# Weighted sums of an attention in fp32 instead of split f16, and rope terms summed by VectorE

### What does this kernel compute?

```python
q = _apply_rope_subspace(q, DR)
k = _apply_rope_subspace(k, DR)
scale = 1.0 / np.sqrt(DH).astype(np.float32)
scores = jnp.einsum('bhqd,bhkd->bhqk', q, k) * scale
...
attn = jax.nn.softmax(scores, axis=-1)
out = jnp.einsum('bhqk,bhkd->bhqd', attn, v)
```

### Which lines change?

All 512 steps take one exponential per tile, to fp32 (`probs_whole`, five slots), and one fp32 matmul per tile and 128 queries, with an fp32 copy of the values (`v_whole`). The split path stays in the code but no step uses it. For rope, VectorE writes the cosine term to SBUF, multiplies the sine term in place in its PSUM bank, and adds the two; GpSimd keeps only the rope low half.

```diff
-SLOTS = 5
-WIDE = 3
+SLOTS = 1
+WIDE = 1
...
+WHOLES = 5
+WHOLE_STEPS = range(STEPS)
...
-                work = [(math.floor(rope_at(*rope)) + 1.5, "add", r) for r, rope in enumerate(ropes)]
-                work += [(math.floor(rope_at(*rope)) + 3.5, "rope_low", r) for r, rope in enumerate(ropes)]
-                work += [(n + 1, "low", n) for n in range(ALL) if not by_vector(n)]
...
+                work = [(math.floor(rope_at(*rope)) + 3.5, "rope", r) for r, rope in enumerate(ropes)]
+                work += [(n + 1, "low", n) for n in range(ALL) if not whole(n)]
...
+                def whole_exponentials(n):
+                    m = whole_steps(n)
+                    if m >= WHOLES:
+                        act.wait_ge(probs_used, wholes[m - WHOLES] + 1)
+                    for i in range(2):
+                        tile = 2 * n + i
+                        act.wait_ge(scores_ready, tile + 1)
+                        act.activation(probs_whole[:, m % WHOLES, i], scores[tile % SCORES][:], ACT.Exp,
                                        scale=float(DH0) ** -0.5).then_inc(probs_ready, 1)
...
-                        table = keep["sin"] if part else keep["cos"]
-                        dve.tensor_tensor(term[r % 2][part][:], bank, table[:, c * CH:(c + 1) * CH], ALU.mult
-                                          ).then_inc(aux_free, 1)
+                        cols = slice(c * CH, (c + 1) * CH)
+                        if part == 0:
+                            dve.tensor_tensor(term[r % 2][:], bank, keep["cos"][:, cols], ALU.mult
+                                              ).then_inc(aux_free, 1)
+                        else:
+                            dve.tensor_tensor(bank, bank, keep["sin"][:, cols], ALU.mult).then_inc(rope_turned, 1)
+                            if r >= ROPED:
+                                dve.wait_ge(lo_ready, r - ROPED + 1)
+                            dve.wait_ge(aux_free, unit_no["rope", (of, h, c, 0)] + 1)
+                            dve.wait_ge(rope_turned, r + 1)
+                            dve.tensor_tensor(roped[r % ROPED][:], bank, term[r % 2][:], ALU.add
+                                              ).then_inc(aux_free, 1)
...
+                        dve.tensor_copy(v_whole[h % 2][:, tiles, 0:DH0], rows)
                         dve.tensor_copy(v[h % 2][:, tiles, 0:DH0], rows).then_inc(v_own, 1)
...
+                        if whole(n):
+                            ins = pe.matmul(out, probs_whole[:, m, i, queries], v_whole[h % 2][:, kt, :], start=first,
+                                            stop=last, skip_group_check=True)
+                            continue
```

More of the change, by code:

```diff
@@ L181, in _ @@
                     dve.memset(keep["v"][m][:, :, DH0:DH0 + 1], 1.0)
+                    dve.memset(keep["v_whole"][m][:, :, DH0:DH0 + 1], 1.0)
                 dve.wait_ge(x_in, 16)
@@ L258, with whole, whole_steps, split_steps @@
 QRING = 4
[L259 to L274, removed]
+WHOLES = 5
+WHOLE_STEPS = range(STEPS)
+def whole(n):
+    return n % STEPS in WHOLE_STEPS
+def whole_steps(n):
+    return sum(whole(i) for i in range(n))
+def split_steps(n):
+    return sum(not whole(i) for i in range(n))
 def rope_at(kind, h, c):
@@ L317, in heads @@
         kb = keep["k_b"]
-        v = keep["v"]
+        v, v_whole = keep["v"], keep["v_whole"]
         probs = sb("probs", [P, WIDE, 2, CH], F32)
         probs_hi = sb("probs_hi", [P, SLOTS, 2, CH], F16)
+        probs_whole = sb("probs_whole", [P, WHOLES, 2, CH], F32)
         probs_lo = sb("probs_lo", [P, SLOTS, 2, CH], F16)
-        term = [[sb(f"rope_term{i}{j}", [P, CH], F32) for j in range(2)] for i in range(2)]
+        term = [sb(f"rope_term{i}", [P, CH], F32) for i in range(2)]
         roped = [sb(f"roped{i}", [P, CH], F32) for i in range(ROPED)]
@@ L331, in heads @@
         aux = [ps(f"aux{i}", [P, CH], F32) for i in range(AUX)]
[L332 to L336, removed]
+        (aux_full, aux_free, rope_turned, hi_ready, lo_ready, shift_ready, scores_ready, probs_ready, low_ready,
+         probs_used, inv_ready, norm_ready, v_own) = (
+            sem(n) for n in ("aux_full", "aux_free", "rope_turned", "hi_ready", "lo_ready", "shift_ready",
+                             "scores_ready", "probs_ready", "low_ready", "probs_used", "inv_ready", "norm_ready",
+                             "v_own"))
         ident, ident16 = keep["ident"], keep["ident16"]
@@ L343, in heads @@
         rope_no = {r: n for n, r in enumerate(ropes)}
+        wholes = [n for n in range(ALL) if whole(n)]
         def chunk(kind, h, c):
@@ L352, in _ @@
             def _(pool):
[L353 to L359, removed]
                 def rope_low(r):
@@ L369, in low_half @@
                 def low_half(n):
-                    slot, wide = n % SLOTS, pool_steps(n) % WIDE
+                    slot, wide = n % SLOTS, split_steps(n) % WIDE
                     pool.wait_ge(probs_ready, 2 * n + 2)
                     pool.tensor_tensor(probs_lo[:, slot], probs[:, wide], probs_hi[:, slot], ALU.subtract
-                                       ).then_inc(pool_low, 1)
-                work = [(math.floor(rope_at(*rope)) + 1.5, "add", r) for r, rope in enumerate(ropes)]
-                work += [(math.floor(rope_at(*rope)) + 3.5, "rope_low", r) for r, rope in enumerate(ropes)]
-                work += [(n + 1, "low", n) for n in range(ALL) if not by_vector(n)]
+                                       ).then_inc(low_ready, 1)
+                work = [(math.floor(rope_at(*rope)) + 3.5, "rope", r) for r, rope in enumerate(ropes)]
+                work += [(n + 1, "low", n) for n in range(ALL) if not whole(n)]
                 for _, kind, n in sorted(work):
-                    if kind == "add":
-                        rope_add(n)
-                    elif kind == "rope_low":
+                    if kind == "rope":
                         rope_low(n)
@@ L390, in high_halves @@
                     a, b, cols = chunk(kind, h, c)
-                    act.wait_ge(rope_sum, r + 1)
+                    act.wait_ge(aux_free, unit_no["rope", (kind, h, c, 1)] + 1)
                     if kind == "k":
@@ L396, in exponentials @@
                 def exponentials(n):
-                    slot, wide = n % SLOTS, pool_steps(n) % WIDE
+                    slot, wide = n % SLOTS, split_steps(n) % WIDE
                     if n >= SLOTS:
                         act.wait_ge(probs_used, n - SLOTS + 1)
-                    if not by_vector(n) and pool_steps(n) >= WIDE:
-                        act.wait_ge(pool_low, pool_steps(n) - WIDE + 1)
+                    if split_steps(n) >= WIDE:
+                        act.wait_ge(low_ready, split_steps(n) - WIDE + 1)
                     for i in range(2):
@@ L406, in exponentials @@
                         act.activation(probs_hi[:, slot, i], bank, ACT.Exp, scale=float(DH0) ** -0.5)
-                        act.activation(bank if by_vector(n) else probs[:, wide, i], bank, ACT.Exp,
+                        act.activation(probs[:, wide, i], bank, ACT.Exp, scale=float(DH0) ** -0.5
+                                       ).then_inc(probs_ready, 1)
+                def whole_exponentials(n):
[6 more added lines that the diff above has]
+                        act.activation(probs_whole[:, m % WHOLES, i], scores[tile % SCORES][:], ACT.Exp,
                                        scale=float(DH0) ** -0.5).then_inc(probs_ready, 1)
@@ L412, in _ @@
                 for _, kind, n in sorted(work):
-                    if kind == "exp":
+                    if kind == "exp" and whole(n):
+                        whole_exponentials(n)
+                    elif kind == "exp":
                         exponentials(n)
@@ L429, in empty @@
                         r = rope_no[of, h, c]
-                        if r >= 2:
-                            dve.wait_ge(rope_sum, r - 1)
-                        table = keep["sin"] if part else keep["cos"]
-                        dve.tensor_tensor(term[r % 2][part][:], bank, table[:, c * CH:(c + 1) * CH], ALU.mult
-                                          ).then_inc(aux_free, 1)
+                        cols = slice(c * CH, (c + 1) * CH)
[10 more added lines that the diff above has]
+                                              ).then_inc(aux_free, 1)
                     elif kind == "v":
@@ L474, in normalise @@
                                       ).then_inc(norm_ready, 1)
[L476 to L480, removed]
-                dve.wait_ge(keep["rope_in"], 2 * 16)
[L483 to L488, removed]
+                dve.wait_ge(keep["rope_in"], 2 * 16)
+                for _, kind, arg in units:
+                    if kind == "norm":
                         normalise(arg)
@@ L549, in score @@
                     if tile >= SCORES:
[L550 to L554, removed]
+                        pe.wait_ge(probs_ready, tile - SCORES + 1)
                     key = 2 * (n % KPAIR) + i
```

(19 more changed lines are left out.)

### Where does the old version spend its time?

How to read it: one execution, slowest core, us unless ns; L and a number is a source line. 1 busy time by engine, 2 the same in 40 slices (tenths; PEclk the granted TensorE clock), 3 DMA queues, 4 the chain that set the end, 5 groups by cost and what they waited for, 6 DMA issues and landing times. The chain is left out here.

```text
span 3047.0 us, 57597 instructions
## 1 busy us (share of the span) xinstructions
PE 2220.4 (73%) x22908; PEld 1302.9 (43%) x22908; DVE 1764.1 (58%) x3370; ACT 1753.7 (58%) x3518; POOL 1976.5 (65%) x1374
## 2 busy tenths in 40 slices
PE   3899899999999899999698416555556555545587
PEld 1456565555556565556464102223223222222244
DVE  8777777777777777775696835334343333334113
ACT  2688888888888888889365404334334333333252
POOL 4899999999999999999362371434344333333400
PEclk9999999999999999999798756666666667675578
DMA  3000000000000000000001110000000000000001
GB/s 113 2 2 2 2 2 2 2 2 2 2 2 2 2 2 2 2 2 2 17 25 36 32 26 16 14 14 15 14 14 14 14 14 15 14 14 14 14 1 33
DMA packets 37189, 39.58 MB, mean 13 GB/s; under 512 B 16240, under 2 KB 25664, under 8 KB 36160
## 3 DMA queue, kind: packets, MB, share of 16 engines
q0 software_dynamic: 16384, 16.81, 2.9%
q1 hardware_dynamic: 20544, 19.15, 2.0%
HBM read 34.35 MB, written 1.57 MB: 12 GB/s over the span
## 5 line engine op out<-in xcount | busy, mean ns | idle before, releaser
L372 POOL TENSOR_TENSOR probs_lo<-probs,probs_hi 128x1024 f16<-128x1024 f32 x512 | 1080.2, 2134 | 7.4 <-ACT probs L407 7.3
L1344 POOL DMA_INDIRECT far<-key_table,placeT x512 | 491.9, 961 | 759.6 <-PE a_ctx L1567 478.3
L447 DVE TENSOR_REDUCE part_max<-aux 128x1 f32<-128x512 f32 x1024 | 697.1, 689 | 244.9 <-PE aux L522 242.4
L406 ACT ACTIVATE probs_hi<-scores 128x512 f16<-128x512 f32 x1024 | 624.8, 610 | 164.2 <-PE scores L559 131.2
L407 ACT ACTIVATE probs<-scores 128x512 f32<-128x512 f32 x1024 | 630.7, 616 | 0.0
L577 PE MATMUL acc<-v,probs_hi 128*128 128x65 f16 x4096 | 450.4, 193 | 2.1 <-POOL probs_lo L372 2.1
L579 PE MATMUL acc<-v,probs_hi 128*128 128x64 f16 x4096 | 451.9, 195 | 0.0
L581 PE MATMUL acc<-v,probs_lo 128*128 128x65 f16 x4096 | 450.4, 193 | 0.0
L558 PE MATMUL scores<-q_a,k_a 128*128 128x512 f16 x1024 | 392.1, 383 | 53.2 <-ACT probs L407 53.1
L577 PEld LDWEIGHTS acc<-v,probs_hi 128*128 128x128 f16 x4096 | 384.4, 97 | 75.5 <-POOL probs_lo L372 2.4
L579 PEld LDWEIGHTS acc<-v,probs_hi 128*128 128x128 f16 x4096 | 381.2, 97 | 75.9 <-issue 0.6
(11 more groups left out here) (280 smaller groups left out, 4263.2 us busy)
## 6 DMA issues: line engine op xcount, KB each, us to landing
far<-key_table,placeT POOLq DMA_INDIRECT x512
e_w<-in_e_w SPq DMA_DIRECT2D x48, 64.0 KB, 1.9
w_stage<-in_wq SPq DMA_DIRECT2D x1, 1024.0 KB, 5.3
w_stage<-in_wq_sw SPq DMA_DIRECT2D x1, 1024.0 KB, 7.2
w_stage<-in_wk SPq DMA_DIRECT2D x1, 1024.0 KB, 5.0
w_stage<-in_wk_sw SPq DMA_DIRECT2D x1, 1024.0 KB, 4.8
cos<-in_cos SPq DMA_DIRECT2D x1, 1024.0 KB, 5.6
sin<-in_sin SPq DMA_DIRECT2D x1, 1024.0 KB, 7.6
```

Source lines behind the costliest of these rows:

```text
L372: pool.tensor_tensor(probs_lo[:, slot], probs[:, wide], probs_hi[:, slot], ALU.subtract).then_inc(pool_low, 1)
L406: act.activation(probs_hi[:, slot, i], bank, ACT.Exp, scale=float(DH0) ** -0.5)
L447: dve.tensor_reduce(part_max[g % 2][:, n % QT, n // QT:n // QT + 1], bank, AX.X, ALU.max).then_inc(aux_free, 1)
L1344: pool.indirect_dma_start(far[m][:, i, :], None, keep["table"], bass.IndirectOffsetOnAxis(ap=placeT[t % PLACES][:, i:i + 1], axis=0)).then ...
```

### How long did it take before?

| | |
|---|---|
| median time of 3 runs | 3057.75 us (3044.19 to 3059.52) |
| profiled execution, its own time | 3048.83 us |
| its span | 3047.0 us |
| PE (TensorE matmul) busy | 2220.4 us, 73% |
| DVE (VectorE) busy | 1764.1 us, 58% |
| ACT (ScalarE) busy | 1753.7 us, 58% |
| POOL (GpSimd) busy | 1976.5 us, 65% |
| low halves on POOL, L372 | 512 of 2134 ns |
| rope sums on POOL, L358 | 128 of 1272 ns |
| exponentials on ACT, L406 and L407 | 1024 of 610 ns and 1024 of 616 ns |

### What did the forecast say?

TensorE was to bound the kernel: 3.42 to 3.49 us a step against 2.68 us, over 512 steps 380 to 415 us more, taken as 375 us for overlapping waits. Predicted 3433 us, range 3380 to 3505 us.

### Faster or slower?

The edit cost 15.1% of the run time.

The kernel takes 3519.11 us (median of 10 runs, 3503.75 to 3530.46) against 3056.4 us before (10 runs, 3042.79 to 3073.7): a ratio of 1.1513, 95% interval 1.1481 to 1.1545. It became 463 us slower, more than the 375 us that were forecast, and lies 14 us above the forecast range.

What follows compares the result with a forecast made beforehand.

Steps and rivals of the forecast that it cites:

- the 375 us that were forecast: Whole kernel: the loss taken as likeliest, 375 us, set against 380 to 415 us over 512 steps as some waits overlap.
- the forecast range: Whole kernel: predicted time between 3380 and 3505 us, around 3433 us; slower was given 0.92.
- GpSimd set the pace before and TensorE would after: Changed stage: GpSimd, 2.68 us a step, sets the pace before; relieved of work, it leaves TensorE to set it.
- a record of these products costs about 0.11 us by its weights and not by its columns: fp32 weighted sums on TensorE: weight load sets about 0.11 us a record, 1.72 to 1.78 us for 16 records.
- TensorE's step would be 3.42 to 3.49 us: TensorE, each step: 2.48 - 0.74 + 1.75 = 3.49 us, or some 3.42 us if 2.48 us holds modelled tails.
- the loss 380 to 415 us: Whole kernel: 0.74 to 0.81 us more a step than GpSimd's 2.68 us, over 512 steps 380 to 415 us.
- the rope sum costs nothing since VectorE stays below TensorE: VectorE: gains a sum for each rope chunk and two value copies a head, yet stays below TensorE; no time added.
- waits would overlap: Whole kernel: some waits overlap, so 375 us was taken instead of 380 to 415 us.

### Why was the prediction wrong?

The main cause of the measured 463 us is the fp32 weights of the weighted sums: a record costs by the columns of weights that it loads and not by those that move. A step's sums went from 24 f16 matmuls at 31 ns (0.74 us) to 16 fp32 records, two to a product, at 108 ns (1.73 us): 0.99 us more on TensorE, over 512 steps some 507 us. TensorE had stood idle for 30.6 us of each 400 before, which took up some 100 us of that. With the fp32 sums alone, and the rope sums left on GpSimd, the kernel took 3449 us, 391 us more than before. A second cause gives the other 70 us: the rope sums on VectorE delay a small reduction of the row maxima, and TensorE waits for it.

- That GpSimd set the pace before and TensorE would after: right. GpSimd went from 399.2 to 32.2 us of 400, TensorE stood at 384.5.
- That a record of these products costs about 0.11 us by its weights and not by its columns: right. The trace of the changed kernel shows 108 ns. With 16 instead of 65 moving columns, 16 records took 1.70 instead of 1.73 us at full clock; with 64 instead of 128 columns of weights, and so half the rows of the result, they took 1.07 us. The Trainium skill, "TensorE: Matmul & The Clock Gate", section "LDWEIGHTS (loading the stationary operand)", puts a load at its number of columns divided by 1.2, in ns, whatever the rows; by estimate that is 107 ns for 128 columns and 53 ns for 64. The trace agrees with the first, at 108 ns a record; for the second 67 ns were measured, and the measurement decides. The Trainium skill, "TensorE: Matmul & The Clock Gate", section "Weight-path perf modes — Fast Weight Load (FWL) and DoubleRow", has a load about twice as fast for full 128 columns of any type but fp32. The two traces, with 31 ns a record in f16 and 108 ns in fp32, agree with the direction; the factor between their records is 3.5, and the measurement decides.
- That TensorE's step would be 3.42 to 3.49 us, and the loss 380 to 415 us: close, for the fp32 sums by themselves, and a hair high. With the rope sum left on GpSimd the stage lasted 1744 us, 3.41 us a step against 2.65 before, and the 391 us lie in that range.
- That the rope sum costs nothing since VectorE stays below TensorE, and that waits would overlap so that 375 us is the likeliest: wrong, and this is the step that failed. VectorE is indeed busy for only 249 of 400 us. But the sum stands in its fixed list just ahead of the reduction of the row maxima to `shift`, which TensorE needs before it can go on, and TensorE, now the slowest engine, waited there 63 times for 69.7 us in all. With the rope sum back on GpSimd the kernel was 70 us faster. With the same work and only the reduction moved ahead of the rope products it was 77 us faster, and TensorE was busy for 400 of 400 us. In the kernel before, the same wait came to 49.4 us in all, but there GpSimd set the pace and TensorE had time to lose.

The forecast was set below its own sum of 380 to 415 us because waits would overlap, and the runs showed the reverse: the wait came on top. With 70 us for it, 375 us would have become some 445 us, just inside the range; the 391 us of the fp32 sums and the 70 us together are 461 of the measured 463.

### What carries over to other kernels?

An fp32 matmul with few moving columns cost here what its weights cost, 108 ns a record with 65 columns and 106 ns with 16. So fewer, wider-typed products can be slower than three times as many narrow ones (1.73 against 0.74 us a step here), and a row with the same weights elsewhere in the trace, 0.11 us a record before the change, tells it beforehand. When the pace passes to another engine, its waits must be priced anew: one that cost nothing before can now be on the path. An engine with a low busy share can still be late at one point of its list; look at what stands in the list ahead of whatever the slowest engine waits for.

### What did the runs show of the hardware?

With 16 instead of 65 moving columns per fp32 record and nothing else changed, TensorE stayed just as busy by the records (390.26 of 400 us from 800 to 1200 us), yet the granted clock there fell from 1.00 to 0.71 on average, with stretches at 0.50. At that level 16 records took 3.27 us instead of 1.70, and the kernel took 4096 us. This is one run of one kernel; what made the clock fall was not tested.
